# Between an expert layer and attention: where the mask is awaited, how GpSimd closes its stage, how q, k, v weights are loaded

### What is the reference?

```python
x = L0_attn_x                                    # 2 x 8192 x 1024, float32
x = x + 0.5 * ffn(layernorm(x), gate_w, expert_w)
x = x + attn(layernorm(x), Wqkv, Wout, bout)
x = x + 0.5 * ffn(layernorm(x), gate_w, expert_w)

def ffn(x, gate_w, expert_w):                    # 8 experts, the best one for each token
    chosen = argmax(einsum('bsh,eh->bse', x, gate_w), axis=-1)
    return x + expert_w[chosen] @ x
def attn(x, Wqkv, Wout, bout):                   # 16 heads of 64
    q, k, v = split(x @ Wqkv); q, k = rope(q), rope(k)
    a = softmax(q @ k.T / 8 + bias)              # bias: keys up to 128 tokens away, else -inf
    return (a @ v) @ Wout + bout
```

### What does the change do?

VectorE's wait for the mask moves from ahead of the attention stage to the first masked score. GpSimd's drain at the end of the first stage is replaced by a write of 8 zeros to a tile of its own, which adds the 1 to the barrier. Each of wv, wk, wq is loaded by one DMA of 1,024 rows of 1,024 elements in place of two of 1,024 half rows of 512; the order is now wv, then wk, wq (before: wv by halves, then wk, wq, wk, wq by halves), and one semaphore counts each.

```diff
-    s_wk, s_wq, s_wv, s_wo = ring("ld_wk", 2), ring("ld_wq", 2), ring("ld_wv", 2), sem("ld_wo")
+    s_wk, s_wq, s_wv, s_wo = sem("ld_wk"), sem("ld_wq"), sem("ld_wv"), sem("ld_wo")
...
-                t.wait_ge(s_wv[b], 16)
+                t.wait_ge(s_wv, 16)
...
-                    t.wait_ge(s_wk[b // 4], 16)
+                    t.wait_ge(s_wk, 16)
...
-                    t.wait_ge(s_wq[b // 4], 16)
+                    t.wait_ge(s_wq, 16)
...
-        v.wait_ge(s_msk, 16)
         mine(v.memset(vv4[:, :, :, 64:65], 1.0))
...
             v.wait_ge(s_sc, j + 1)
+            if j == 0:
+                v.wait_ge(s_msk, 16)
...
-        def load_qkv(wt, c0, h, sm_):
-            g.dma_start(wt[:].rearrange("p (k f) -> p k f", f=D)[:, :, h * 512:(h + 1) * 512],
-                        wqkv_d[:, c0 + h * 512:c0 + (h + 1) * 512].rearrange(
-                            "(k p) f -> p k f", p=128)).then_inc(sm_, 16)
-
-        for h in range(2):
-            load_qkv(wv, 2048, h, s_wv[h])
+        def load_qkv(wt, c0, sm_):
+            g.dma_start(wt[:].rearrange("p (k f) -> p k f", f=D),
+                        wqkv_d[:, c0:c0 + D].rearrange("(k p) f -> p k f", p=128)).then_inc(sm_, 16)
+
+        load_qkv(wv, 2048, s_wv)
         for s in range(XR):
             g.wait_ge(s_sct[s], stores_of(NSL[0], XR, s) * 16)
-        g.drain().then_inc(s_bar, 1)
+        g.memset(pad[:], 0.0).then_inc(s_bar, 1)
         g.wait_ge(s_bar, nb_all)
...
         rope_table(0)
-        for h in range(2):
-            load_qkv(wk, 1024, h, s_wk[h])
-            load_qkv(wq, 0, h, s_wq[h])
+        load_qkv(wk, 1024, s_wk)
+        load_qkv(wq, 0, s_wq)
         g.dma_start(msk[:], biasq_d[:, :]).then_inc(s_msk, 16)
         rope_table(1)
...
+    pad = keep("pad", 8, F32, 4)
```

### What does the profiler show before the change?

One profiled execution on the slowest core, in us unless ns is written; L12 is line 12 of the kernel. 1 busy time (PEld: TensorE's weight loads), 2 busy tenths in 40 slices (PEclk: granted clock), 3 DMA queues, 4 the chain that ended last, 5 costly groups with the idle time before them and its releaser, 6 DMA issues.

```text
span 1042.3 us, 18283 instructions; the slowest of 8 cores (1026.8 to 1042.3 us)
## 1 busy us (share of the span) xinstructions
PE 718.0 (69%) x4968; PEld 402.5 (39%) x5048; DVE 526.4 (51%) x1377; ACT 480.6 (46%) x782; POOL 327.1 (31%) x319
## 2 busy tenths in 40 slices
PE   5820149995003978788888888888887777708996
PEld 2100124442001444454444554445555555504553
DVE  0041236782004367666566666665655454257874
ACT  0000135562004445666665666656655475306762
POOL 1043125774200143322312322122211110065884
PEclk9955569998556999999998999989988886658999
DMA  8999993743899222359873685201111087174741
GB/s 255 244 169 176 194 214 105 236 152 71 155 159 196 81 42 42 90 94 140 134 119 52 117 135 120 62 6 37 47 42 42 5 271 258 54 269 159 237 145 42
DMA packets 36797, 134.60 MB, mean 129 GB/s; under 512 B 7264, under 2 KB 15072, under 8 KB 31456
## 3 DMA queue, kind: packets, MB, share of 16 engines
q0 software_dynamic: 25904, 79.62, 39.0%
q1 hardware_dynamic: 10800, 53.82, 16.0%
HBM read 157.95 MB, written 50.33 MB: 200 GB/s over the span
## 4 chain that ended last, share of the span: by engine, by line
PE 49%; DMA 18%; DVE 13%; issue 10%; ACT 4%; POOL 3%; POOLq 2%; DVEq 1%; SPq 0%; ACTq 0%
PE big L397 11%; PE p_d L558 10%; DMA xs<-x,idx 7%; PE p_d L543 6%; PE p_d L534 4%; DVE raw L858 4%; DMA msk<-biasq 4%; DMA xtg<-xt 3%; PE p_a L598 3%; PE p_t L500 3%; PE p_s L488 2%; PE big L461 2%; DMA x<-x 2%; PE p_a L594 2%; POOLq L1129 2%
## 5 line engine op out<-in xcount | busy, mean ns | idle before, releaser
L1159 POOL TENSOR_TENSOR t<-raw,rc 128x512 bf16<-128x512 bf16 (+2 forms) x80 | 81.7, 1024 | 427.2 <-ACT raw L991 415.0
L397 PE MATMUL big<-w,xTs 128*128 x745 | 179.5, 392 | 3.2 <-ACT xTs L944 1.2
L971 ACT ACTIVATE pp<-p_s,mxn 128x384 bf16<-128x384 f32 x256 | 140.4, 582 | 89.0 <-DVE mxn L808 87.0
L808 DVE CUSTOM_DVE_ANT_0 p_s<-p_s,msk 128x384 f32<-128x384 f32 x256 | 137.8, 580 | 60.6 <-PE p_s L488 59.8
L979 ACT COPY pT<-p_t 128x768 bf16<-128x768 bf16 x128 | 102.5, 801 | 70.5 <-PE p_t L500 68.6
L397 PEld LDWEIGHTS big<-w,xTs 128*128 128x128 bf16 x768 | 75.5, 100 | 87.7 <-issue 12.0
L769 DVE SCALAR_TENSOR_TENSOR xs<-big,xs 128x512 f32<-128x512 f32 x96 | 65.1, 690 | 36.0 <-PE big L397 29.4
L413 PE MATMUL ptx<-idb,xn 128*128 128x128 bf16 x384 | 32.5, 233 | 71.4 <-ACT xn L935 71.3
L858 DVE TENSOR_TENSOR raw<-p_a,rsn 128x512 bf16<-128x512 f32 (+2 forms) x80 | 48.6, 608 | 57.7 <-PE p_a L569 56.2
L919 ACT ACTIVATE lnv<-smv,epsc 128x1 f32<-128x1 f32 x48 | 14.2, 295 | 136.5 <-DVE smv L734 133.9
L1077 POOL TENSOR_SCALAR xs<-xs,sat,sbt 128x1024 f32<-128x1024 f32 x48 | 57.4, 1196 | 55.5 <-ACT xn L935 53.6
(11 more groups left out here) (116 smaller groups left out, 1127.2 us busy)
## 6 DMA issues: line engine op xcount, KB each, us to landing
w<-wexp POOLq DMA_DIRECT2D x16, 1024.0 KB, 44.2
wexp_bf<-wexp POOLq DMA_DIRECT2D x16, 1024.0 KB, 12.0
w<-wexp_bf SPq DMA_DIRECT2D x16, 1024.0 KB, 14.7
xtg<-xt SPq DMA_DIRECT2D x5, 2048.0 KB, 17.9
lx<-x SPq DMA_DIRECT2D x18, 512.0 KB, 7.0
x<-x SPq DMA_DIRECT2D x16, 512.0 KB, 5.4
x2d<-x SPq DMA_DIRECT2D x16, 512.0 KB, 3.1
wv<-wqkv POOLq DMA_DIRECT2D x2, 1024.0 KB, 14.4
```

What stands on the lines that cost most here:

```text
L397: mm = t.matmul(dst, lhsT, w_k[p][k][:, bass.ds(v, 512)], start=k == 0, stop=k == KC - 1)
L808: v.tensor_tensor_reduce(sc, sc, edge, 1.0, -NEG, ALU.add, ALU.min, mxn[:, i:i + 1]).then_inc(s_mx, 1)
L971: s.activation(pp[j % 2][:, h * 384:(h + 1) * 384], p_s[:, h * 512: h * 512 + 384], AF.Exp, bias=mxn[:, i:i + 1], scale=-1.0).then_inc(s_e ...
L1159: g.tensor_tensor(t1[i % 3][:, 0:m * 128], raw[i % 4][:, 0:m * 128], rc[c % 2][:, f0:f0 + m * 128], ALU.mult).then_inc(s_t1, 1)
```

### How fast was the old version?

| what | before |
|---|---|
| time, median of 3 runs | 1033.08 us (1033.01 to 1037.78) |
| profiled execution: its own time | 1043.83 us |
| profiled execution: span of its slowest core (core 0) | 1042.3 us |
| spans of the other cores | 1026.8 to 1039.9 us |
| TensorE busy | 718.0 us (69%) |
| TensorE weight loads busy | 402.5 us (39%) |
| VectorE, ScalarE, GpSimd busy | 526.4, 480.6, 327.1 us |
| chain that ended last, by engine | PE 49%, DMA 18%, VectorE 13%, issue 10% |

### Did it help?

The edit saved 3.0% of the run time.

| what | before | after |
|---|---|---|
| time, median | 1034.38 us (4 runs, 1033.01 to 1037.78) | 1003.08 us (4 runs, 1001.64 to 1006.16) |
| ratio, 95% interval | | 0.9697 [0.9662, 0.9731] |
| profiled execution: its own time | 1043.83 us | 1002.75 us |
| profiled execution: span of its slowest core | 1042.3 us (core 0) | 1001.2 us (core 1) |
| TensorE busy | 718.0 us (69%) | 728.9 us (73%) |

The change makes the kernel faster by 31 us, 3.0%. The forecast was 984 us. The page of before counts 4,968 matmuls and the page after 5,048 for the same work (some records are missing), so the two busy times of TensorE are not to be compared closely.

A forecast was written before the change was run, and what follows sets the result against it. The prediction held that other engines' waits for drain and mask keep TensorE idle before attention. First q at 305 against 355.2 saves 50 us, less a microsecond or two: 1033 - 49 = 984 us, between 973 and 997.

The forecast's parts named there:

- VectorE's wait for mask and drain holds the path, and goes: Between first expert layer and attention: without both waits, barrier opens near 255 and statistics begin near 264 instead of 316.
- First v 28 us after wv: At the start of attention: 15.4 us from first statistics to first v matmul, putting it at 280, against 331.5 before.
- The arrival of wq, put at 304 to 306: Weight loads behind wv: the same 40 us as before give mask at 310, wq about 308, with 304 to 306 likely.
- Whole rows arrive sooner: Weight loads: whole rows halve the number of pieces, so wq lands at 304 to 306 rather than about 308.
- The forecast's way to end slower: Whole rows run at half rate: wv 36 us, the rest 72, wq near 360, time 1038 us; chance of slower 0.02.
- From the first q on, nothing changes: After the first q matmul: TensorE works through the same list nearly without gaps, so almost all the saving reaches the end.
- The sum: First q at 305 against 355.2 saves 50 us, less a microsecond or two for x1 rows: 1033 - 49 = 984.

### Why was the prediction wrong?

The main cause of the gain is the place of the mask's wait. With that one wait moved and all else as before, the kernel took 1001.98 us, ratio 0.9658 [0.9631, 0.9685]; the whole change measured 1003.08 us, 0.9697 [0.9662, 0.9731]. With the drain gone and whole rows, but the mask awaited early, it took 1030.10 us (0.9934). The direction was forecast with this reason. The size was not: 49 us were forecast, 31 measured. The main cause of the shortfall is that the first matmul with wq ("first q") waits for all of wq, which landed 63.8 us after wv was sent (mean of the cores) and not at the 52 to 54 that the forecast had.

- **VectorE's wait for mask and drain holds the path, and goes.** Right. Statistics of the first x1 tile began 12.9 us after wv was sent (260.15 against 247.21, one core); forecast were 11.7 (264 against 252.3).
- **First v 28 us after wv.** Nearly right: 32.1 in the mean of the cores. The first four x1 tiles load beside wv, and the fourth tile's statistics began only at 270.23.
- **The arrival of wq, put at 304 to 306.** This step failed. Measured from the sending of wv, the forecast gave 52.7 us to the first q; it was 63.9 in the mean and 65.6 on the slowest core, 11.57 of them a plain wait of TensorE for wq. The forecast took the 40 us in which tables, wk, wq and mask had arrived before and set them behind wv, as if that stretch were the queue's own. But in it VectorE stood still, and only four x1 tiles loaded. When VectorE runs, seven more tiles of 512 KB and one more tile (`x<-x`, also 512 KB) are asked for ahead of the landing of wq. With VectorE held again until the mask, wq landed 46.8 us after its own sending (slowest core of each run), which is 51.4 after that of wv, close to the forecast's 52.7; in the change it took 60.8. So the forecast's arrival was right for a VectorE that stands still, and the change itself takes that condition away, at a cost of 14 us. That x1 loads are the cause is shown for 8.4 us of them: with tiles 4 to 10 cut to an eighth, wq took 52.4. What the other 6 are stays open; in that run the thin loads and the `x<-x` tile remain, and the other engines are at work.
- **Whole rows arrive sooner.** Not seen, and the forecast leaned on it for 2 to 4 us. With the mask's wait moved and the drain gone, the mask, last behind the weights, landed 66.7 us after wv was sent with half rows and 65.6 with whole rows (means of the cores). The forecast's way to end slower, whole rows at half the rate with 36 us for wv, did not come either: wv took 24.3.
- **Whole rows as a cost that the forecast didn't see.** With halves in the order k, q, k, q the first q needs half of wk and half of wq, with whole rows all of both. Half rows with the mask's wait moved and the drain gone gave first q at 52.0 us and 993.19 us, ratio 0.9579 [0.9554, 0.9604]. So the removal of the drain is worth 9 us (1001.98 to 993.19), and whole rows give about as much back. With half rows TensorE waited 2.29 us for wq, with whole rows 11.57: most of what the x1 loads cost is paid only because the first user waits for the last byte.
- **From the first q on, nothing changes.** Right: 675.7 us before, 676.1 after.
- **The sum.** The forecast took this stretch, from the sending of wv to the first q, from 102.9 to 52.7 us. In a second trace of each kernel it went from 98.2 to 64.3 in the mean of the cores. Of the 16 us that are missing, 12 are the later first q; 5 are the trace that the forecast started from, the slowest core of a long execution.

The Trainium skill, "DMA: Bandwidth & Descriptors", section "Issuing engines are not separate DMA queues", says that DMAs from SyncE and GpSimd run on the same 16 engines and interleave. The runs agree: wk, in GpSimd's queue, took 43.4 us with SyncE's later x1 tiles beside it and 35.3 without.

### What carries over to other kernels?

Put a wait at the first use of what it waits for. Ahead of the stage, as here, it can hold the stage until everything that stands ahead of that load in its queue has landed (55 us of VectorE for a mask of 288 KB, with the drain already gone). When a wait is taken away, the engine behind it starts loads of its own, so the time that a queue needed while that engine stood still may not be carried over: the price here was 14 us. Before loads are merged into larger ones, ask what the first user needs: with equal bytes and equal queue time, two halves in the order of use let it start 12 us sooner here.

### What did the runs show of the hardware?

- The number of pieces cost the weight queue next to nothing here: within 240 to 345 us GpSimd's queue moved 8,624 packets with half rows and 5,504 with whole rows (one core each), and the mask behind the weights landed 66.7 and 65.6 us after wv was sent (means of the cores).
- Beside whole rows in one queue the loads of the other took longer. With half rows in GpSimd's queue SyncE's x1 tiles took 8.9 us in the median and the first v came 28.9 us after wv (mean of the cores); with whole rows 10.6 and 32.1. The Trainium skill, "DMA: Bandwidth & Descriptors", section "Queues, rings and completion order", says that a DMA engine alternates between queues packet by packet. The numbers would fit that; no run here separates it from other causes.
- GpSimd's drain ended only after the loads in flight had landed. In the kernel with the mask's wait moved alone the two halves of wv took 11.5 and 16.5 us (core 3); the second, sent at about 251.0, landed near 267.5, and the next instruction behind the drain came at 270.97. In the three traces with the drain (two of the kernel before, one of this), on all eight cores, that instruction came 3.4 to 3.5 us after the landing of the second half, while that half took 14.1 to 17.1 us. So the drain follows the landing and is not a fixed time; with a write of zeros in its place that instruction came 2.6 us after the sending of wv (249.84 against 247.21).
